# One score load a step, the first product as two passes of eight 32-row tiles, and two filler places in a row

## The diff under test

There is one load of scores a step, into a ring of four buffers that both TensorE and GpSimd read. Its layout is (8 queries x 16 heads) on all 128 partitions by two tiles. The fixed bias stays in a tensor of its own, `ker_rows`. `up` makes both tiles of a step in one go: a pass of eight matmuls over the bias (row groups of 32, two tiles side by side in columns) and a pass of eight that adds the scores to the same PSUM. All four banks of `p_up` belong to one step, and `up` starts when both GELUs of the step before are done. The order on TensorE is now up, place 0, down, place 1, place 2, and on VectorE place 0, logits, place 1, place 2. The weights are laid out on GpSimd from two replicated loads and a mask, in place of memsets and many small loads.

```diff
-        xa = sb("xa", [P, RING // 2, 2, 2, L])
-        sc = sb("sc", [P, 2, 2, L])
+        ker_rows = sb("ker_rows", [P, 2, L])
+        xa = sb("xa", [P, RING, 2, L])
...
-        p_up = ps("p_up", [P, 2, 2, L])
+        p_up = ps("p_up", [P, ROW_GROUPS, L])
...
+            sp.dma_start(pair[:], c["c_pair"]).then_inc(consts, 16)
+            for kind in range(2):
+                sp.dma_start(w_rep[:, C * kind:C * (kind + 1)],
+                             w1[H * kind:H * (kind + 1), :].unsqueeze(0).broadcast_to([P // H, H, C])).then_inc(consts, 16)
+            sp.dma_start(w_rep[:, 2 * C:], w2.unsqueeze(0).broadcast_to([P // C, C, H])).then_inc(consts, 16)
...
                 sp.wait_ge(up_done, 2 * g + 2)
-                sp.dma_start(xa[2 * H:6 * H, s % 2, :, :, w].rearrange("p c a n -> p (c a) n"),
-                             rows.rearrange("(m i) h n -> (i h) m n", m=4)).then_inc(x_loaded[s % 2], 16)
                 sp.wait_ge(sc_ready, g + 1)
-                sp.dma_start(sc[:, s % 2, :, w], rows.rearrange("(c i) h n -> (i h) c n", c=2))\
-                    .then_inc(sc_loaded[s % 2], 16)
+                sp.dma_start(xa[:, s % RING, :, w], rows.rearrange("(t i) h n -> (i h) t n", t=2))\
+                    .then_inc(x_loaded[s % RING], 16)
...
-                    pool.wait_ge(sc_loaded[s % 2], 16 * (16 * b + (4 * ib + s // 2)) + 16)
-                    nc.gpsimd.tensor_tensor(pr[:, 2 * s:2 * s + 2, w], sc[:, s % 2, :, wx], ker_mask[:, :, wx], ALU.add)\
+                    pool.wait_ge(x_loaded[s % RING], x_landed(b, ib, s))
+                    nc.gpsimd.tensor_tensor(pr[:, 2 * s:2 * s + 2, w], xa[:, s % RING, :, wx], ker_mask[:, :, wx], ALU.add)\
...
-                    act.wait_ge(up_done, g + 1 + RING)
-                    nc.scalar.activation(hid[:, t % HIDS, :, 0:n_keys], p_up[:, t % 2, :, 0:n_keys], ACT.Gelu,
+                    act.wait_ge(up_done, g + 1 + 2 * RING)
+                    two = slice(2 * (t % 2), 2 * (t % 2) + 2)
+                    nc.scalar.activation(hid[:, t // 2 % 2, two, 0:n_keys], p_up[:, two, 0:n_keys], ACT.Gelu,
...
-                    read(s, 1)
                     if s:
                         logits(b, ib, s - 1)
                     elif not first:
                         logits(*before(b, ib), STEPS - 1)
+                    read(s, 1)
                     read(s, 2)
...
-                for k in range(4):
-                    for half in range(2):
-                        r, to = half * HH, 2 * H * k
-                        last_mm = nc.tensor.matmul(p_down[to:to + 2 * H, half, 0:n_keys], w_down[r:r + HH, :],
-                                                   hid[r:r + HH, 2 * (s % 2) + k // 2, k % 2, 0:n_keys],
+                for i in range(ROW_GROUPS):
+                    for t in range(2):
+                        r, to = t * HH, 2 * H * i
+                        last_mm = nc.tensor.matmul(p_down[to:to + 2 * H, t, 0:n_keys],
+                                                   w_down[r:r + HH].rearrange("p c h -> p (c h)"),
+                                                   hid[r:r + HH, s % 2, i, 0:n_keys],
                                                    start=True, stop=True)
...
-                def up(t):
-
-                    g = 64 * b + (16 * ib + t)
-                    s = t // 2
+                def up(s):
+
                     n_keys = n_keys_at(ib, s)
-                    pe.wait_ge(x_loaded[s % 2], 16 * (16 * b + (4 * ib + s // 2)) + 16)
-                    pe.wait_ge(gelu_done, g + 1)
-                    for k in range(2):
-                        for half in range(2):
-                            r, q = half * HH, (half ^ k) * HH
-                            last_mm = nc.tensor.matmul(p_up[q:q + HH, t % 2, half, 0:n_keys], w_up[r:r + HH, :],
-                                                       xa[r:r + HH, s % 2, half ^ k, t % 2, window(ib, s)],
-                                                       start=True, stop=True)
-                    last_mm.then_inc(up_done, 1)
+                    pe.wait_ge(gelu_done, 64 * b + (16 * ib + 2 * s) + 2)
+                    for kind, rows in ((1, ker_rows[:]), (0, xa[:, s % RING])):
+                        if kind == 0:
+                            pe.wait_ge(x_loaded[s % RING], x_landed(b, ib, s))
+                        for i in range(ROW_GROUPS):
+                            for t in range(2):
+                                r, q = PE_ROWS * i, t * HH
+                                mm = nc.tensor.matmul(p_up[q:q + HH, i, 0:n_keys],
+                                                      w_up[r:r + PE_ROWS, kind].rearrange("p c n -> p (c n)"),
+                                                      rows[r:r + PE_ROWS, t, window(ib, s)],
+                                                      start=(kind == 1), stop=(kind == 0))
+                            if kind == 0 and i % 2 == 1:
+                                mm.then_inc(up_done, 1)
...
-                    up(2 * s)
+                    up(s)
                     fill(s, 0)
-                    up(2 * s + 1)
-                    fill(s, 1)
                     if s:
                         down(b, ib, s - 1)
                     elif not first:
                         down(*before(b, ib), STEPS - 1)
+                    fill(s, 1)
                     fill(s, 2)
```

More of the change, by code:

```diff
@@ L41 @@
 STD_SLOTS = 4
+PE_ROWS = 32
+ROW_GROUPS = P // PE_ROWS
 QK = (0, 2, 1, 3)
@@ L47 @@
          8: ((0, 2), (0, 2), (1, 0), (1, 1), (1, 2), (2, 0), (2, 1), (3, 0))}
-HIDS = 4
 S, SD = 8, 16
@@ L83, in shape_constants @@
         "c_merge": merge.reshape(P, 4 * SD),
+        "c_pair": np.stack([k // H % 2 == 0, k // H % 2 == 1, k // C % 2 == 0, k // C % 2 == 1], -1).astype(f),
     }
@@ L696, in sem @@
             return ctx.enter_context(nc.semaphore(name))
-        HC = HALF * C
         HH = HALF * H
@@ L703, in attention @@
         wo = sb("wo", [P, PAIRS, D])
-        w_up = sb("w_up", [P, HC // 2])
-        w_down = sb("w_down", [P, HH // 2])
+        w_rep = sb("w_rep", [P, 2 * C + H])
+        pair = sb("pair", [P, 4])
+        w_up = sb("w_up", [P, 2, 2, C])
+        w_down = sb("w_down", [P, 2, H])
         cols = sb("cols", [P, 12])
@@ L709, in attention @@
         ker_mask = sb("ker_mask", [P, 2, L])
-        xa = sb("xa", [P, RING // 2, 2, 2, L])
-        sc = sb("sc", [P, 2, 2, L])
+        ker_rows = sb("ker_rows", [P, 2, L])
+        xa = sb("xa", [P, RING, 2, L])
         std = sb("std", [P, STD_SLOTS, 2 * L])
-        hid = sb("hid", [P, HIDS, 2, L])
+        hid = sb("hid", [P, 2, ROW_GROUPS, L])
         pr = sb("pr", [P, TILES, L])
@@ L732, in attention @@
         room = pT[:].rearrange("p k h n -> p (k h n)")
-        dist, mask, ker = (room[:, 2 * k * L:2 * (k + 1) * L] for k in range(3))
-        p_up = ps("p_up", [P, 2, 2, L])
+        dist, mask = (room[:, 2 * k * L:2 * (k + 1) * L] for k in range(2))
+        ker = ker_rows[:].rearrange("p t n -> p (t n)")
+        p_up = ps("p_up", [P, ROW_GROUPS, L])
         p_down = ps("p_down", [P, 2, L])
         p_gap = ps("p_gap", [P, 2, L])
-        zeroed = sem("a_zeroed")
         wqkv_loaded = sem("wqkv_loaded")
@@ L751, in attention @@
         tables = sem("tables")
-        ker_placed = sem("ker_placed")
+        nets = sem("nets")
         xT_loaded = [sem(f"xT_loaded{i}") for i in range(QB)]
@@ L758, in attention @@
         s_stored = [sem(f"s_stored{i}") for i in range(STD_SLOTS)]
-        x_loaded = [sem(f"a_x_loaded{i}") for i in range(RING // 2)]
-        sc_loaded = [sem(f"sc_loaded{i}") for i in range(2)]
+        x_loaded = [sem(f"a_x_loaded{i}") for i in range(RING)]
         up_done = sem("a_up_done")
@@ L775, in attention @@
         N_KER = 5
-        N_CONST = 3 + 2 * 2 * 2 + 2 * 2
+        N_CONST = 3 + 2 + 1 + 1
         PROLOGUE = 4 + 2 * N_PAIRS[0] + 4
@@ L867, in window, with x_landed @@
             return slice(L - n_keys_at(ib, s), L)
+        def x_landed(b, ib, s):
+            return 16 * (8 * b + (2 * ib + s // RING)) + 16
         def keys(ib, t):
@@ L920, in _ @@
                 rotate(half)
-            sp.wait_ge(zeroed, 1)
-            for half in range(2):
[L923 to L929, removed]
-            sp.dma_start(wo[:], w_o.rearrange("(c k) n -> k c n", k=P)).then_inc(consts, 16)
-            sp.wait_ge(ker_ready, 1)
-            for r in range(RING):
-                for half in range(2):
[L935 to L938, removed]
+            sp.dma_start(pair[:], c["c_pair"]).then_inc(consts, 16)
[3 more added lines that the diff above has]
+            sp.dma_start(w_rep[:, 2 * C:], w2.unsqueeze(0).broadcast_to([P // C, C, H])).then_inc(consts, 16)
+            sp.dma_start(wo[:], w_o.rearrange("(c k) n -> k c n", k=P)).then_inc(consts, 16)
             def store_scores(b, ib, j):
@@ L1046, in _ @@
         def _(pool):
-            nc.gpsimd.memset(w_up[:], 0.0)
-            nc.gpsimd.memset(w_down[:], 0.0).then_inc(zeroed, 1)
```

(15 more changed lines are left out.)

## The program it belongs to

```python
scores = jnp.einsum('bhid,bhjd->bhij', q, k) * scale
kerple = -p * jnp.log1p(a * dist[None])
attn_t = jnp.transpose(scores, (0, 2, 3, 1))                     # heads last
kerple_t = jnp.broadcast_to(jnp.transpose(kerple, (1, 2, 0))[None], attn_t.shape)
combined = jnp.concatenate([attn_t, kerple_t], axis=-1)          # 32 = 16 scores + 16 biases
hdn = jax.nn.gelu(jnp.dot(combined, w1) + b1, approximate=False) # 32 x 32: first product
refined = jnp.dot(hdn, w2) + b2                                  # 32 x 16: second product
scores = scores + kerple[None] + jnp.transpose(refined, (0, 3, 1, 2))
scores = jnp.where(causal[None, None], scores, -jnp.inf)
out = jnp.einsum('bhij,bhjd->bhid', jax.nn.softmax(scores, axis=-1), v)
```

## Baseline

| | us |
|---|---|
| median of 3 runs | 2004.61 (2002.35 to 2016.86) |
| profiled execution: time, span | 2012.07, 2010.2 |
| TensorE matmul busy | 1696.4 (84%) |
| VectorE busy | 1157.0 (58%) |
| ScalarE busy | 1071.8 (53%) |
| GpSimd busy | 522.4 (26%) |
| all of up (p_up), of down (p_down) busy on TensorE | 329.4, 175.1 |
| first-product matmuls waited for the DMA of xa | 9.5 in 2 waits |
| TensorE, projections behind VectorE's oT | 15.4 in 14 waits |
| TensorE, transposes behind VectorE's std | 27.6 in 40 waits |
| TensorE, scores behind VectorE's std | 23.2 in 36 waits |
| mean granted TensorE clock | 0.967 of full speed |

### One profiled run, no edit

One profiled execution on the slowest core, in us unless ns is written; L12 is line 12 of the kernel. 1 busy time (PEld: TensorE's weight loads), 2 busy tenths in 40 slices (PEclk: granted clock), 3 DMA queues, 4 the chain that ended last, 5 costly groups with the idle time before them and its releaser, 6 DMA issues.

```text
span 2010.2 us, 49512 instructions
## 1 busy us (share of the span) xinstructions
PE 1696.4 (84%) x19408; PEld 917.3 (46%) x19408; DVE 1157.0 (58%) x2646; ACT 1071.8 (53%) x1967; POOL 522.4 (26%) x409
## 2 busy tenths in 40 slices
PE   3426989998478998899899889989988999998897
PEld 1211222322344565456455545644564565456445
DVE  5853444443346666666666666666656665665554
ACT  1214787888034555464555446455634645565464
POOL 0100000000233423342333234233323423342321
PEclk9999999999779999999999999999999989999899
DMA  2013333332456756774775577477657746764662
GB/s 66 31 44 104 114 118 123 126 124 90 148 172 219 228 148 190 238 211 115 242 225 177 174 226 211 134 228 234 184 150 224 235 123 197 239 196 143 217 200 82
DMA packets 314987, 334.30 MB, mean 166 GB/s; under 512 B 134812, under 2 KB 259356, under 8 KB 314652
## 3 DMA queue, kind: packets, MB, share of 16 engines
q1 hardware_dynamic: 314780, 331.39, 54.0%
HBM read 204.16 MB, written 92.54 MB: 148 GB/s over the span
## 4 chain that ended last, share of the span: by engine, by line
PE 53%; DVE 9%; DMA 6%; SPq 2%; issue 2%; ACT 2%; DVEq 0%; POOL 0%; ACTq 0%; POOLq 0%
PE p_up L1397 13%; PE p_gap L1310 9%; PE p_gap L1333 8%; PE p_gap L1354 7%; PE p_down L1379 6%; DMA rsb<-r_scratch 4%; DVE std L1137 4%; PE p_gap L1293 3%; PE p_gap L1407 3%; PE p_gap L1366 3%; DVE pr L1222 2%; DMA s_scratch<-std 1%; DVE pT L1196 1%; ACT pr L1104 1%; DVE raw_sin L1154 1%
## 5 line engine op out<-in xcount | busy, mean ns | idle before, releaser
L1114 ACT ACTIVATE hid<-p_up,cols 128x160 f32<-128x160 f32 (+31 forms) x512 | 344.6, 699 | 604.1 <-PE p_up L1397 603.2
L1080 POOL TENSOR_TENSOR pr<-sc,ker_mask 128x32 f32<-128x32 f32 (+31 forms) x256 | 335.8, 1312 | 907.9 <-DMA sc<-s_scratch 834.4
L1397 PE MATMUL p_up<-xa,w_up 64*64 64x16 f32 (+31 forms) x4096 | 329.4, 408 | 12.7 <-DMA xa<-s_scratch 9.5
L519 ACT ACTIVATE e_hid<-e_phid,b1c 128x1024 f32<-128x1024 f32 x256 | 265.7, 1114 | 65.6 <-PE e_phid L611 65.6
L1137 DVE TENSOR_SCALAR std<-p_gap 128x512 f32<-128x512 f32 (+1 forms) x352 | 209.8, 637 | 142.2 <-PE p_gap L1310 137.8
L1310 PE MATMUL p_gap<-kk,raw 64*128 64x384 f32 (+3 forms) x1024 | 255.1, 504 | 35.5 <-DVE std L1137 23.2
L1196 DVE COPY pT<-p_gap 128x512 f32<-128x512 f32 x320 | 217.7, 689 | 106.4 <-PE p_gap L1333 104.7
L1104 ACT ACTIVATE pr<-pr,nmx 128x80 f32<-128x80 f32 (+31 forms) x512 | 256.2, 501 | 9.4 <-DVE nmx L1222 8.8
L1222 DVE CUSTOM_DVE_ANT_0 pr<-p_down,pr 128x80 f32<-128x80 f32 (+31 forms) x512 | 200.4, 428 | 94.4 <-PE p_down L1379 89.9
L1333 PE MATMUL p_gap<-a_ident,pr 128*128 128x128 f32 x1280 | 204.7, 287 | 33.7 <-DVE std L1137 27.6
L1333 PEld LDWEIGHTS p_gap<-a_ident,pr 128*128 128x128 f32 x1280 | 136.2, 142 | 188.2 <-issue 109.5
(11 more groups left out here) (96 smaller groups left out, 1498.8 us busy)
## 6 DMA issues: line engine op xcount, KB each, us to landing
s_scratch<-std SPq DMA_DIRECT2D x112, 512.0 KB, 4.6
gs<-gT_scratch SPq DMA_DIRECT2D x128, 256.0 KB
rot<-raw_sin SPq DMA_DIRECT2D x256, 128.0 KB, 3.5
s_scratch<-std SPq DMA_DIRECT2D x64, 384.0 KB, 3.9
rsb<-r_scratch SPq DMA_DIRECT2D x128, 128.0 KB, 3.9
xa<-s_scratch SPq DMA_DIRECT2D x8, 512.0 KB, 4.7
sc<-s_scratch SPq DMA_DIRECT2D x8, 512.0 KB, 6.3
xa<-s_scratch SPq DMA_DIRECT2D x8, 496.0 KB, 5.2
```

Source lines behind the costliest of these rows:

```text
L519: nc.scalar.activation(hid[:, j % AB], p_hid[:, j % HB], ACT.Gelu, bias=b1c[:, ep:ep + 1])\
L1080: nc.gpsimd.tensor_tensor(pr[:, 2 * s:2 * s + 2, w], sc[:, s % 2, :, wx], ker_mask[:, :, wx], ALU.add)\
L1114: nc.scalar.activation(hid[:, t % HIDS, :, 0:n_keys], p_up[:, t % 2, :, 0:n_keys], ACT.Gelu, bias=cols[:, 3:4]).then_inc(gelu_done, 1)
L1397: last_mm = nc.tensor.matmul(p_up[q:q + HH, t % 2, half, 0:n_keys], w_up[r:r + HH, :], xa[r:r + HH, s % 2, half ^ k, t % 2, window(ib, s)] ...
```

## On the chip

New time over old: 1.0079, so slower.

The changed kernel takes 2020.34 us (median of 9 runs, 2005.02 to 2026.03), against 2002.35 us for the kernel before in the same comparison (9 runs). The ratio is 1.0079, with a 95% interval of 1.0048 to 1.0109, so the change makes the kernel about 0.8% slower.

The account below looks back on a forecast made before the run. The prediction took TensorE, 84% busy over the attention, to set the end. It summed 2004.6 + 42 - 13 - 12 = 2022 us, 8 times in 10 between 1972 and 2062 us.

Parts of the forecast that it names:

- GELU, 2 x 0.70 us behind a whole up, should fit beneath fillers and down: In the attention, the two GELUs of 0.70 us each after a whole up were to be hidden, adding nothing.
- The new order takes VectorE's cover away, 42 us: Place 2 on TensorE waits for VectorE, behind logits and a read: 13 steps x 8 batches x 0.4 us = 42 us more.
- Joining the products saves 13 us: Two ups in a row save about 0.1 us in the half of 256 steps where a filler stood between: 13 us less.
- The load that goes away gives 12 us: Dropping one load of scores shortens TensorE's waits for xa (9.5 us) and partly those behind oT (15.4 us): 12 us less.
- Eight small tiles cost what four large ones do: In up, a pass of eight smaller tiles was to cost what one of four does, about 1.09 us at 512 keys.

## Looking back

### Why the prediction was right in its time and wrong in its reasons

The forecast was 2022 us, and 2020.34 us came out. The sum was right because its errors cancelled, and that was luck. It had 42 us for stalls behind the new order (up in one go, and VectorE's logits ahead of its read of place 1), 13 us back for joined products, 12 us back for the load that goes away, and nothing for the GELU or for the smaller tiles.

**The main cause of the loss is the hand-over between up and the GELU.** After the change the first GELU of a step waits for up's second pass, which finishes both tiles (its release stands behind four of that pass's eight products, but these run side by side, and it starts as late as behind all of them), and the next up waits until both GELUs are done. The kernel before, with the new order but its old products, took 2000.09 us, 1.0007 times the kernel before (0.9979 to 1.0034). With up also held for both GELUs it took 2000.63 us (1.0008, 0.9986 to 1.0031). With the first GELU also held for both tiles it took 2011.27 us (1.0074, 1.0044 to 1.0104), against 1.0079 for the whole change: the last two waits together, on the old tiles and loads, make 13 of the 18 us (2011.27 less 1998.04 us, the kernel before in the same comparison). They were shown by putting them into the old kernel; no run took the late start of the GELU out of the changed one.

The timeline shows the late start, first of the kernel with the order and the hold alone, then of the whole change, then of the kernel with the late GELU, each at 432 keys (start us, duration us):

```profile
1760.04 1.68 PE L1397 MATMUL p_up<-xa,w_up 64*64 64x432 f32 x16
1761.13 1.85 ACT L1114 ACTIVATE hid<-p_up,cols 128x864 f32<-128x864 f32 x2 [2.10 <-PE p_up L1397]
```

```profile
1775.01 0.98 PE L1395 MATMUL p_up<-ker_rows,w_up 32*64 32x432 f32 x16
...
1776.82 1.85 ACT L1110 ACTIVATE hid<-p_up,cols 128x864 f32<-128x864 f32 x2 [2.20 <-PE p_up L1395]
```

```profile
1765.97 1.68 PE L1397 MATMUL p_up<-xa,w_up 64*64 64x432 f32 x16
...
1767.78 1.85 ACT L1114 ACTIVATE hid<-p_up,cols 128x864 f32<-128x864 f32 x2 [2.15 <-PE p_up L1397]
```

From the start of up to the GELU it is 1.09, 1.81 and 1.81 us. The 0.72 us hurt where nothing is left to hide them, and that is nearly always around a table load of ScalarE: between the eight exponentials of a half block and the next GELU the trace has an ACT_TABLE_LOAD of 1.28 us. At step 5 of a fourth block the exponentials are done, ScalarE stands idle, and the load begins only when up is far enough, first with the order and the hold alone, then in the whole change:

```profile
1424.50 1.28 ACT L1114 ACT_TABLE_LOAD   x1 [1.79 <-PE p_up L1397]
```

```profile
1438.39 1.28 ACT L1110 ACT_TABLE_LOAD   x1 [1.84 <-PE p_up L1395]
```

So the load stands in the path from up over the two GELUs to the next up, and the later start lengthens that path. In the last two blocks of the last batch ScalarE is busy up to the table load, and TensorE has little other work. In the kernel with the late GELU, the ten waits of up of 0.6 us or more behind the GELU, 12.5 of the 13.9 us, all follow a step with such a load: seven at step 5 of a fourth block, three in the last batch. The time from one step's up to the next one's, worked out from the timelines, shows where (the last batch is from its first up to the end):

| | order and hold | late GELU too | whole change |
|---|---|---|---|
| step 5 of a fourth block (mean of batches 1 to 6), us | 4.69 | 5.40 | 5.31 |
| whole last batch, us | 198.7 | 205.4 | 206.0 |
| step 6 of the last block, us | 7.87 | 9.25 | 9.22 |

Seven batches times 0.7 us and 6.7 us in the last are 11.6 us, against 12.8 us between the attention stages of the first two (1448.6 and 1461.4 us).

In the last block a clock that falls adds to the wait. The rows of up at 496 keys there, of the order alone, the whole change and the late GELU:

```profile
1962.42 2.02 PE L1397 MATMUL p_up<-xa,w_up 64*64 64x496 f32 x16 [1.75 <-ACT hid L1114]
```

```profile
1977.66 1.96 PE L1395 MATMUL p_up<-ker_rows,w_up 32*64 32x496 f32 x16 [3.34 <-ACT hid L1110]
1979.37 1.91 PE L1395 MATMUL p_up<-xa,w_up 32*64 32x496 f32 x16
```

```profile
1967.99 3.59 PE L1397 MATMUL p_up<-xa,w_up 64*64 64x496 f32 x16 [3.48 <-ACT hid L1114]
```

After a wait of 1.75 us the products took 2.02 us; after 3.34 us they took 3.62 us (1979.37 + 1.91 - 1977.66), and after 3.48 us 3.59 us. The stretches that begin with these rows, of the order alone and of the whole change, give the granted clock (third number from the end): 1.00 of full speed in one, 0.56, mostly at the lower level of 1.2 GHz, in the other.

```profile
1962.40:1966.90 4.50, 4.26 (x41) 1.54 (x41) 1.60 (x5) 2.89 (x3) 2.36 (x1) 1.00 0.03 12
```

```profile
1977.60:1984.20 6.60, 6.54 (x56) 2.27 (x57) 1.05 (x3) 2.07 (x3) 0.00 (x0) 0.56 0.00 0
```

The Trainium skill, "TensorE: Matmul & The Clock Gate", section "HAM oscillation — how this bites in real kernels", says of a kernel with long waits that they put TensorE's clock back to half and that the work behind them starts slow. The trace agrees, by the 0.56 above.

Point by point:

- *"GELU, 2 x 0.70 us behind a whole up, should fit beneath fillers and down"*: this is the step that failed. It holds in most steps, and fails where ScalarE changes its table between exponentials and GELU and where fillers have run out. I had counted GELU's length, and neither when it may start (0.72 us later) nor the 1.28 us of the table load in front of it. It cost 13 us where I had put nothing.
- *The new order takes VectorE's cover away, 42 us*: the stalls came, and larger. With the order alone transposes waited 41.7 us behind VectorE's copy pT instead of 1.9 us, and scores 35.1 us behind its std instead of 20.2 us (from 540 us on). But the order as a whole was neutral: 2000.09 us against 1999.45 us. The term stood by itself, without what the same order gives back.
- *Joining the products saves 13 us*: right in kind, too small. Fillers stood between the two ups at 20 of 32 key counts, in 157 of 256 steps and not half, and joining saved 0.18 us a step, 202 against 173 us. I had compared one up at 320 keys with a joined pair at 336 keys, which hides part of it.
- *The load that goes away gives 12 us*: counted where the order had it already. VectorE's wait for the inverse sums (38.6 us in the profile of before) and the 15.4 us of TensorE's waits behind oT went away with the order alone, on the old loads; with the single load under the old order (2023.63 us) they were gone too, so the two together gain them once. Under the new order, the changed kernel with a second, unread load took 2018.14 us, and with its load released late 2014.40 us, so neither traffic nor release shows in the time. What the profiles show of the load is at the start of the attention: TensorE waits 1.7 us for xa where it waited 9.5 us, and the first batch takes 175.4 us against 178.2 us with the order alone.
- *Eight small tiles cost what four large ones do*: nearly. From start to what follows, with the order the same, all ups of 256 steps take 279.9 us against 273.3 us (sum over key counts of the median, times 8), 6.6 us or 0.026 us a step. The Trainium skill, "TensorEngine Tiling (Array Packing)", section "Key Properties", says that tiles load weights and multiply independently, in parallel. The trace agrees: at 512 keys the sixteen rows of a pass, 0.6 us each, fit in 1.1 us, and the two passes held TensorE 1.90 us where two rounds of four larger products for each tile held it 1.88 us.

The terms measured are then about 0 for the order with its joined products, where I had 29 us (42 - 13), 13 us for the hand-over, where I had nothing, 6.6 us for the tiles, where I had nothing, and some 3 us back at the start, where I had 12 us: 17 us in all, against 18 us between the medians. The split between the last three is shown to a few us only: the intervals are 5 to 6 us wide to either side, and the terms for the tiles and the start come from profiles and not from a run of their own. How much an earlier release of up gives back stays open too: the changed kernel, with the first half of up's bias pass waiting for the first GELU alone, took 2008.89 us, 1.0050 (1.0024 to 1.0076), an interval that overlaps that of the change.

### What to carry to other kernels

When two products are joined, ask when the reader of the first may start, and when the writer may come back, as well as what the joined products cost: half a product's delay on both sides of a hand-over is paid where the reader has more to do before it can answer, here the 1.28 us of a table load that began only when up let it. Whether a table load placed ahead of that wait would win the loss back, no run tried. An order that takes cover away in one place gives it in another; price both sides, or try the order alone, before a stall list is read as lost time. And look at the last block by itself: with fillers gone, a wait there costs its length and then the clock.

### What the runs showed of the hardware

A TensorE wait of 1.75 us in the last block left the clock at 1.00; one of 2.67 us in that block of the changed kernel was followed by a stretch of 3.2 us at a granted mean of 0.54, and one of 3.34 us by 6.6 us at 0.56. ScalarE's table load took 1.28 us at each of its 128 changes between exponentials and GELU, and the 64 in front of a GELU were preceded by 55 us of idle time behind up in all. The stage of the gates and experts, with the same instructions in every kernel, took 505.4 to 518.5 us in the profiled executions, 13 us apart where 18 us were to be explained, so a single profile beside another says little of a change of this size until its stages are compared one by one. Even a stage can mislead: the attention took 1458.7 us in the one profile of the kernel before and 1441.9 us in that of the new order alone, while the medians, 1999.45 and 2000.09 us, are alike.
